# A two-layer graph kernel: all PSUM evictions go from ScalarE to VectorE, and the first layer fetches four tiles instead of three per two rounds row by row

## The chip, the cores and the metric

One core of one Trainium2 chip runs the kernel. The metric is the device time of one execution in microseconds (us); the time before is the median of three runs. The engines are called by the profile's names: PE is TensorE's matmul (PEld its weight loads), DVE is VectorE, ACT is ScalarE, POOL is GpSimd, SP is SyncE. PE, DVE and ACT compute; POOL issues indirect gathers; SP and ACT issue plain DMAs.

## The reference

Two graph layers and a layer norm. `x` has 12,500 nodes of 256 features, and there are 200,000 edges sorted by `dst`; hidden rows have 512 features.

```
h   = (1 + eps1) * x + segment_sum(x[src], dst)        # 256 wide
h   = relu(relu(h @ W1a + b1a) @ W1b + b1b)            # 512 wide
h   = (1 + eps2) * h + segment_sum(h[src], dst)        # 512 wide
out = relu(h @ W2a + b2a) @ W2b + b2b                  # 256 wide
result = layernorm(x + out)
```

## The kernel before

**Windows.** The edges are cut into 112 windows of 14 tiles of 128 edges (the last has 9). For one tile the kernel brings the 128 source rows into SBUF, builds a 128x128 one-hot matrix from `dst` and lets PE multiply the two, so that a window's 14 products add up in PSUM (`sum_ps`) to the segment sum of some 112 nodes. Four windows make a round (28 rounds for each layer), two windows a half (`h`): windows 0 and 1 of round `r` are added while PE multiplies the half that holds windows 2 and 3 of round `r-1`, and windows 2 and 3 while it multiplies the half with windows 0 and 1. An odd and an even round make a pair; a layer is a first round, 13 pairs and a last round.

**Layer 0 and layer 1.** Because W2a is linear, layer 0 multiplies its hidden rows by W2a at once and stores the result in DRAM (`hidden`); layer 1 sums rows of `hidden`, adds b2a, takes relu, multiplies by W2b, adds `resid` (the rows of `x`) and normalizes.

**How rows come in.** POOL gathers one tile with one indirect DMA (L567), tiles 12 and 13 of a window first, into a ring of four windows in layer 0 and of two windows in layer 1; it may reuse a slot when PE has summed that window's group (`groups_summed`) or, for tiles 12 and 13, when DVE has split it (`low_done`). A few tiles per pair, each tile 11 of its window, are listed in `FETCHED`: POOL leaves these out, and SP and ACT fetch the 128 rows with one plain DMA each (`fetch_rows`, L357 loads 20 row addresses at a time into registers, L367 issues), the first `SP_ROWS` rows by SP and the rest by ACT. `ACT_QUADS` says how many groups of four rows ACT issues at each of its places (`fetch_chunk`). `fetch_start` (L1117) is DVE's address calculation for the next pair's tile.

**Tiles 12 and 13** are split into a high and a low fp32r part: ACT writes the rounded rows to SBUF (`high`, L817) and to a PSUM bank (L820), DVE subtracts (`low`, L1079).

**Evictions.** In layer 0 a half goes through `z` transposed into `t_ps`, copied to `zT` (L828), times W1a in four blocks of `a_ps` with relu to `aT` (L837), times W1b in four blocks with relu to `hT` (L837 again), times W2a in two blocks of `b_ps` copied to `staged` (L847). In layer 1 the four transposed blocks of `z` get bias and relu on their way to `hT` (L831), and two `b_ps` blocks are read by DVE together with `resid` (L1045). All but the last of these are ACT's. `a_ps`, `t_ps` and `b_ps` have two banks, so PE may be two blocks ahead of whoever evicts.

**Order.** Each engine runs one list in program order; the order is written out by hand. PE in a half of layer 0 (window a, then window b): transposes, first product, part of a's sum, second product, part of a's sum, last product, rest of a's sum, the whole of b's sum. DVE per window: `low` of its tiles 12 and 13, 15 one-hot matrices for the next window (L983), then `z` (L1031) when PE has summed the window. ACT's half in layer 0 begins so:

```
def half_steps(h, j0, rd, stores_before, ends=False):
    copy_transposes(h)
    if layer == 0:
        relu_product(h, aT, b1a_s, 0)
        split_high(a, rd)
        ...
        relu_product(h, hT, b1b_s, MB)
```

Of the kernel before, what the change touches and what calls it, by code (L numbers as in the profile page):

```python
# [41 lines left out]
WINS = 4  # L42
# [26 lines left out]
FETCHED = (((ODD, 2), (EVEN, 1), (EVEN, 3)), ((ODD, 1), (ODD, 3), (EVEN, 1), (EVEN, 3)))  # L69
FETCH_T = TILES - 3  # L70
BUFFERS = max(len(f) for f in FETCHED)
STREAM = (((1, 0), (2, 0), (0, 1)), ((1, 0), (2, 0), (3, 0), (0, 1)))
LAST_TILES = -(-(N_EDGES - (N_WIN - 1) * SPACING) // P)
ROWS_SEM = 32
SP_ROWS = (84, 64)
SP_STEPS = 8
QUAD = 4
ACT_QUADS = (((1, 3, 1, 3), (1, 3, 1, 3), (1, 3, 1, 3), (1, 3, 1, 4)), ((7, 9),) * 4)
# [20 lines left out]
def build(nc, x, src, dst, src_tiles, dst_tiles, w1a, b1a, w1b, b1b, w2a, b2a, w2b, b2b, eps1, eps2, out):  # L99
    ctx = ExitStack()  # L100
    with ctx:
# [686 lines left out]
        def _(act):  # L788
# [11 lines left out]
            for layer in range(2):  # L800
# [22 lines left out]
                def copy_transposes(h):  # L823
                    before = steps_before(h, layer)
                    for k in range(T_STEPS[layer]):
                        act.wait_ge(t_ready, before + k + 1)
                        if layer == 0:
                            nc.scalar.activation(zT[:, :, :].rearrange("p k n -> p (k n)"), t_ps[:, 0, :], ACT.Copy  # L828
                                                 ).then_inc(t_read, 1)
                        else:  # L830
                            nc.scalar.activation(hT[:, k, :], t_ps[:, k % 2, 0:NODES_H], ACT.Relu,  # L831
                                                 bias=b2a_s[:, k:k + 1]).then_inc(t_read, 1)

                def relu_product(h, to, bias, done):
                    for m in range(MB):
                        act.wait_ge(a_ready, h * 2 * MB + done + m + 1)
                        nc.scalar.activation(to[:, m, :], a_ps[:, m % 2, 0:NODES_H], ACT.Relu,  # L837
                                             bias=bias[:, m:m + 1]).then_inc(a_read, 1)

                def copy_products(h, j0, r, between=None):  # L840
                    for j in range(HALF):
                        if j and between:
                            between()
                        if r is not None:
                            act.wait_ge(stored[j0 + j], stores(r))
                        act.wait_ge(b_ready, h * HALF + j + 1)
                        nc.scalar.activation(staged[:, j0 + j, :], b_ps[:, j, :], ACT.Copy).then_inc(b_read, 1)  # L847

# [17 lines left out]
                def half_steps(h, j0, rd, stores_before, ends=False):  # L866

                    a, b = 2 - j0, 3 - j0
                    steady = rd.kind in (ODD, EVEN)
                    q = (0 if rd.kind == ODD else 2) + (0 if j0 else 1)  # L870
                    copy_transposes(h)
                    if layer == 0:
                        relu_product(h, aT, b1a_s, 0)
                        split_high(a, rd)
                        if steady:
                            fetch_chunk(0, q, rd.pair, ends)
                        relu_product(h, hT, b1b_s, MB)
                        if steady:
                            fetch_chunk(1, q, rd.pair, ends)
                        copy_products(h, j0, stores_before,  # L880
                                      (lambda: fetch_chunk(2, q, rd.pair, ends)) if steady else None)
                        split_high(b, rd)
                        if steady:
                            fetch_chunk(3, q, rd.pair, ends)
                    else:
                        split_high(a, rd)
                        if steady:
                            fetch_chunk(0, q, rd.pair, ends)
                        deviation(h)
                        split_high(b, rd)  # L890
                        if steady:
                            fetch_chunk(1, q, rd.pair, ends)

                def round_halves(rd, ends=False):
                    half_steps(2 * rd.r - 1, 2, rd, rd.r - 1, ends)
                    half_steps(2 * rd.r, 0, rd, rd.r, ends)
# [4 lines left out]
                if layer == 0:  # L901
                    act.wait_ge(weights_in, 16 * 8)
                half_steps(2 * first.r, 0, first, None if layer == 0 else first.r)
# [6 lines left out]
                h = 2 * last.r + 1  # L910
                copy_transposes(h)
                if layer == 0:
                    relu_product(h, aT, b1a_s, 0)
                    relu_product(h, hT, b1b_s, MB)
                    copy_products(h, 2, last.r)
                else:
                    deviation(h)

        @block_ctx.vector
        def _(dve):  # L920
# [67 lines left out]
            for layer in range(2):  # L988
# [109 lines left out]
                def sums(rd, j, reused=True, result=None, normal=None):  # L1098

                    r = rd.r  # L1100
                    w = r * WINS + j
# [4 lines left out]
                    if layer and result:  # L1106
                        result_half(*result)
                    if layer and normal:
                        normalize_half(*normal)
# [73 lines left out]
```

## Time and profile before

| | before |
|---|---|
| median of three runs | 3890.94 us (3888.61 to 3894.24) |
| the profiled execution: its own time / its span | 3902.54 us / 3900.8 us |
| PE, POOL, DVE, ACT busy | 90%, 74%, 33%, 20% of the span |
| gathers by POOL: layer 0 / layer 1 | 1524 / 1511 |
| single-row DMAs: SP / ACT | 6712 / 4936 |
| granted TensorE clock, mean | 0.964 of full speed |

The span is from the first to the last instruction on the core; 1.74 us of the execution's own time lie outside it. A busy share counts an instruction from its start to its end. It does not count POOL's work between two gathers, nor the time in which ACT or SP hand out DMAs, so a POOL of 74% and an ACT of 20% can still be full.

### The profile page before, as it was taken

Reading aid. Unit: us, or ns where it says so; the run is one execution under the profiler, and the core shown is the slowest. Engines: PE = TensorE matmul, PEld = TensorE weight load, DVE = VectorE, ACT = ScalarE, POOL = GpSimd, SP = SyncE. Lnnn points to the kernel's source line nnn. Section 1 sums busy time; section 2 is a strip of 40 time slices with the busy share of each in tenths; the row PEclk is TensorE's granted clock in tenths of the full one; section 3 lists DMA queues with packets and bytes.
Section 4 is the critical chain, followed back from the end, with each engine's and each line's share of the span. In section 5 each row is a group of like instructions: output and inputs, shape, how many; then the busy total and the mean of one; then the engine's idle time right before and its main releaser. Section 6 shows DMA issues by size and latency. Waiting matters only on the chain.

```text
span 3900.8 us, 68963 instructions
## 1 busy us (share of the span) xinstructions
PE 3497.1 (90%) x12080; PEld 2200.5 (56%) x12080; DVE 1296.8 (33%) x4877; ACT 765.7 (20%) x1564; POOL 2896.0 (74%) x3044
## 2 busy tenths in 40 slices
PE   5999999899999999999979999989898998998898
PEld 4766766666666666666634444444444444444444
DVE  3222222222222222222234444344343443443343
ACT  1222222222222222222211111111111111111111
POOL 7777777777777777777577777777777777777774
PEclk9999999999999999999989999999999999999999
DMA  5444444444444444444378888888878887887885
GB/s 153 135 132 137 130 136 130 134 130 129 135 129 136 128 136 130 128 135 128 101 232 242 241 259 242 256 243 242 256 242 257 242 255 235 241 257 240 256 243 167
DMA packets 318999, 729.04 MB, mean 187 GB/s; under 512 B 87565, under 2 KB 136280, under 8 KB 318610
## 3 DMA queue, kind: packets, MB, share of 16 engines
q0 software_dynamic: 194032, 596.05, 51.7%
q1 hardware_dynamic: 110976, 118.12, 9.2%
q10 hardware_dynamic: 13602, 11.57, 1.0%
q14 instruction: 375, 3.07, 0.2%
q8 instruction: 14, 0.23, 0.0%
HBM read 681.42 MB, written 44.04 MB: 186 GB/s over the span
## 4 chain that ended last, share of the span: by engine, by line
POOL 32%; PE 31%; issue 15%; ACTq 9%; DMA 6%; SPq 3%; DVE 2%; ACT 1%; POOLq 1%; DVEq 0%
POOL rows L567 32%; PE sum_ps L681 18%; ACTq L367 7%; PE b_ps L747 5%; DMA resid<-in_x 4%; PE a_ps L722 3%; PE sum_ps L694 2%; ACTq L357 2%; PE t_ps L711 1%; SPq L410 1%; DMA rows<-hidden,src_idx 1%; PE b_ps L745 1%; PE sum_ps L666 1%; SPq L367 1%; DVE z L1031 1%
## 5 line engine op out<-in xcount | busy, mean ns | idle before, releaser
L681 PE MATMUL sum_ps<-rows,onehot 128*128 128x256 f32 (+1 forms) x5182 | 1836.5, 500 | 116.2 <-DMA rows<-in_x,src_idx 82.4
L567 POOL DMA_INDIRECT rows<-hidden,src_idx x1511 | 1440.4, 953 | 500.8 <-issue 461.9
L567 POOL DMA_INDIRECT rows<-in_x,src_idx x1524 | 1454.2, 954 | 467.9 <-issue 459.1
L681 PEld LDWEIGHTS sum_ps<-rows,onehot 128*128 128x128 f32 x5182 | 981.3, 195 | 853.1 <-issue 565.8
L983 DVE TENSOR_SCALAR onehot<-iota,dst_rel 128x128 fp32r<-128x128 f32 x3360 | 695.2, 299 | 8.0
L1031 DVE SCALAR_TENSOR_TENSOR z<-own,own_scale,sum_ps 128x256 f32<-128x256 f32 (+1 forms) x224 | 137.4, 614 | 1533.9 <-PE sum_ps L694 1525.6
L722 PE MATMUL a_ps<-aT,w1b_s 128*128 128x256 f32 x1792 | 396.0, 379 | 0.6 <-ACT aT L837 0.6
L747 PE MATMUL b_ps<-w2a_s,hT 128*128 128x512 f32 x896 | 393.8, 593 | 0.6 <-ACT hT L837 0.6
L722 PEld LDWEIGHTS a_ps<-aT,w1b_s 128*128 128x128 f32 x1792 | 341.2, 190 | 46.4 <-ACT aT L837 1.0
L711 PE MATMUL t_ps<-ident,z 128*128 128x128 f32 x672 | 128.9, 316 | 203.9 <-ACT hT L831 123.4
L747 PEld LDWEIGHTS b_ps<-w2a_s,hT 128*128 128x128 f32 x896 | 170.6, 190 | 190.9 <-issue 187.2
L831 ACT ACTIVATE hT<-t_ps,b2a_s 128x256 f32<-128x256 f32 x224 | 95.3, 471 | 906.1 <-PE t_ps L711 516.0
L1079 DVE TENSOR_TENSOR low<-rows,a_ps 128x512 fp32r<-128x512 f32 x222 | 148.6, 685 | 322.8 <-ACT a_ps L820 322.8
L722 PE MATMUL a_ps<-zT,w1a_s 128*128 128x256 f32 x896 | 221.2, 403 | 38.5 <-ACT zT L828 38.5
L747 PE MATMUL b_ps<-w2b_s,hT 128*128 128x256 f32 x896 | 226.7, 397 | 0.0
L711 PEld LDWEIGHTS t_ps<-ident,z 128*128 128x128 f32 x672 | 77.2, 153 | 261.3 <-ACT hT L831 142.1
L694 PE MATMUL sum_ps<-high,onehot 128*128 128x256 f32 (+1 forms) x444 | 215.2, 495 | 2.7 <-DVE low L1079 2.7
L722 PEld LDWEIGHTS a_ps<-zT,w1a_s 128*128 128x128 f32 x896 | 169.8, 200 | 81.7 <-ACT zT L828 52.8
L817 ACT ACTIVATE high<-rows 128x512 fp32r<-128x512 f32 x333 | 206.5, 620 | 27.7 <-DMA rows<-hidden,src_idx 27.4
L1079 DVE TENSOR_TENSOR low<-rows,t_ps 128x512 fp32r<-128x512 f32 x111 | 75.8, 683 | 381.9 <-ACT t_ps L820 381.8
L747 PEld LDWEIGHTS b_ps<-w2b_s,hT 128*128 128x128 f32 x896 | 163.5, 192 | 55.3 <-issue 37.4
L837 ACT ACTIVATE hT<-a_ps,b1b_s 128x256 f32<-128x256 f32 x224 | 106.0, 473 | 336.7 <-PE a_ps L722 336.7
(72 smaller groups left out, 1519.1 us busy)
## 6 DMA issues: line engine op xcount, KB each, us to landing
fetched<-hidden SPq DMA_DIRECT2D x3392, 2.0 KB
fetched<-in_x SPq DMA_DIRECT2D x3320, 1.0 KB
fetched<-hidden ACTq DMA_DIRECT2D x3264, 2.0 KB
hidden<-staged SPq DMA_DIRECT2D x112, 256.0 KB, 2.3
own<-hidden SPq DMA_DIRECT2D x112, 256.0 KB
fetched<-in_x ACTq DMA_DIRECT2D x1672, 1.0 KB
rows<-in_x,src_idx POOLq DMA_INDIRECT x1524, 2.8
rows<-hidden,src_idx POOLq DMA_INDIRECT x1511, 6.2
```

The costliest lines, as they stand in the source:

```text
L367: eng.dma_start(fetched[p:p + 1, b, 0:F_TAB[layer]].bitcast(U8), flat[bass.ds(at, row)].rearrange("(o b) -> o b", o=1)).then_inc(fetch_lan ...
L567: pool.indirect_dma_start(out=rows_at(layer, j, t, t + 1), out_offset=None, in_=table[layer][0:N_NODES, :], in_offset=bass.IndirectOffsetO ...
L681: mm = nc.tensor.matmul(into, onehot[:, j % 2, 1 + t, :].bitcast(F32), tile, start=(t == 0 and not shared), stop=(cut_short and t == LAST_ ...
L694: mm = nc.tensor.matmul(into, onehot[:, j % 2, 1 + t, :], part(tile, layer, j, t, t + 1), start=False, stop=last)
L711: mm = nc.tensor.transpose(into[:, j * P:(j + 1) * P], z[:, j0 + j, k * P:(k + 1) * P], ident[:, :])
L722: mm = nc.tensor.matmul(a_ps[:, m % 2, 0:NODES_H], w[:, k, m * P:(m + 1) * P], inT[:, k, :], start=(k == 0), stop=(k == blocks - 1))
L747: mm = nc.tensor.matmul(into, hT[:, k, j * P:(j + 1) * P], w_last[layer][:, k, :], start=(k == 0 and layer == 0), stop=(k == MB - 1))
L817: nc.scalar.activation(part(high, layer, j, t0, t1).rearrange(form, t=t1 - t0), here, ACT.Copy).then_inc(high_done, 1)
L837: nc.scalar.activation(to[:, m, :], a_ps[:, m % 2, 0:NODES_H], ACT.Relu, bias=bias[:, m:m + 1]).then_inc(a_read, 1)
L983: nc.vector.tensor_scalar(onehot[:, slot, t, :], iota[:, :], dst_rel[:, slot, t:t + 1], None, ALU.is_equal).then_inc(onehot_built, 1)
L1031: nc.vector.scalar_tensor_tensor(out=z[:, j, 0:F], in0=own[:, j, 0:F], scalar=own_scale[:, layer:layer + 1], in1=sum_ps[:, j % 2, 0:F], op ...
L1079: nc.vector.tensor_tensor(part(low, layer, j, t0, t1).rearrange(form, t=t1 - t0), rows_at(layer, j, t0, t1).rearrange(form, t=t1 - t0), hi ...
```

## The change

ACT loses every eviction: it keeps the split (`split_high`), the square root of the layer norm (`deviation`) and the single-row DMAs. DVE gets the evictions, as copies and as add-then-max with the bias, in a new order `half_work`: the transposes' and the first product's evictions first, then `low` and the one-hot matrices (`ready_sum`), then the second product's, then the copies of the last product, then `z`. Layer 0 now has the `FETCHED` list of layer 1: four tiles in a pair and not three. SP takes 60 rows of each fetched tile (before 84 in layer 0 and 64 in layer 1), ACT 68 (before 44 and 64), in two chunks of 32 and 36 rows a half in both layers. In the diff `half_steps` is in ACT's program, `relu_product` and `half_work` are in DVE's.

```diff
-FETCHED = (((ODD, 2), (EVEN, 1), (EVEN, 3)), ((ODD, 1), (ODD, 3), (EVEN, 1), (EVEN, 3)))
+FETCHED = (((ODD, 1), (ODD, 3), (EVEN, 1), (EVEN, 3)),) * 2
-STREAM = (((1, 0), (2, 0), (0, 1)), ((1, 0), (2, 0), (3, 0), (0, 1)))
+STREAM = (((1, 0), (2, 0), (3, 0), (0, 1)),) * 2
-SP_ROWS = (84, 64)
+SP_ROWS = (60, 60)
-ACT_QUADS = (((1, 3, 1, 3), (1, 3, 1, 3), (1, 3, 1, 3), (1, 3, 1, 4)), ((7, 9),) * 4)
+ACT_QUADS = (((8, 9),) * 4,) * 2
...
                 def half_steps(h, j0, rd, ends=False):
-                    copy_transposes(h)
-                    if layer == 0:
-                        relu_product(h, aT, b1a_s, 0)
...
+                    split_high(a, rd)
+                    if steady:
+                        fetch_chunk(0, q, rd.pair, ends)
+                    if layer:
                         deviation(h)
+                    split_high(b, rd)
+                    if steady:
+                        fetch_chunk(1, q, rd.pair, ends)
...
+                def relu_product(h, to, bias, done):
+                    for m in range(MB):
+                        dve.wait_ge(a_ready, h * 2 * MB + done + m + 1)
+                        nc.vector.tensor_scalar(to[:, m, :], a_ps[:, m % 2, 0:NODES_H], bias[:, m:m + 1], 0.0,
+                                                ALU.add, ALU.max).then_inc(a_read, 1)
...
+                def half_work(h, j0, rd, stores_before, reused=True):
+                    a, b = 2 - j0, 3 - j0
+                    copy_transposes(h)
+                    if layer == 0:
+                        relu_product(h, aT, b1a_s, 0)
+                        ready_sum(rd, a, reused)
+                        relu_product(h, hT, b1b_s, MB)
+                        copy_products(h, j0, stores_before)
+                    else:
+                        ready_sum(rd, a, reused)
+                        result_half(h, j0, stores_before, resid_batches(rd.r))
+                    window_z(rd.r * WINS + a, a, rd.r, reused)
+                    ready_sum(rd, b, reused)
+                    if layer:
+                        normalize_half(h, j0)
+                    window_z(rd.r * WINS + b, b, rd.r, reused)
```

DVE in layer 0, in the loop over pairs, for one window before the change (between two `z`); rows that only set a register or wait are printed as REGISTER_ALU and ISA:

```order
L1079 TENSOR_TENSOR low<-rows,t_ps 128x512
L979 ISA
L979 TENSOR_SCALAR dst_rel<-dst_idx,base_all 128x15
L981 REGISTER_ALU
L983 TENSOR_SCALAR onehot<-iota,dst_rel 128x128 x15
L1027 REGISTER_ALU
L1031 SCALAR_TENSOR_TENSOR z<-own,own_scale,sum_ps 128x256
```

The same place after the change (the first two of these rows end the second of two windows; then a half's first window begins, from the last `aT` to the first `hT`; L1056 is the copy of the transposes, L1065 the relu, L935 the one-hot matrices):

```order
L1104 TENSOR_SCALAR fetch_at<-fetch_idx 1x128
L1054 REGISTER_ALU
L1056 COPY zT<-t_ps 128x512
...
L1065 TENSOR_SCALAR aT<-a_ps,b1a_s 128x256
L1030 REGISTER_ALU
L1031 TENSOR_TENSOR low<-rows,t_ps 128x512
...
L935 TENSOR_SCALAR onehot<-iota,dst_rel 128x128 x15
L1064 REGISTER_ALU
L1065 TENSOR_SCALAR hT<-a_ps,b1b_s 128x256
```

So 11 evictions a half now stand in DVE's list, and `low`, which waits for ACT's split, and the 15 one-hot matrices stand between the fourth `aT` and the first `hT`.

ACT in the same loop before the change, from a split to the next half's first eviction:

```order
L817 ACTIVATE high<-rows 128x512
L819 REGISTER_ALU
L820 ACTIVATE t_ps<-rows 128x512
L357 TENSOR_LOAD fetch_at
L367 DMA fetched<-in_x 1x1024 x12
L826 REGISTER_ALU
L828 ACTIVATE zT<-t_ps 128x512
L836 ISA
L837 ACTIVATE aT<-a_ps,b1a_s 128x256
```

And after it, where nothing but splits and rows is left:

```order
L817 ACTIVATE high<-rows 128x512
L819 REGISTER_ALU
L820 ACTIVATE t_ps<-rows 128x512
L357 TENSOR_LOAD fetch_at
L367 DMA fetched<-in_x 1x1024 x20
L357 TENSOR_LOAD fetch_at
L367 DMA fetched<-in_x 1x1024 x16
L810 ISA
L811 REGISTER_ALU
```

Twelve rows stood behind the split of a half's second window, now thirty-six do, and the next split stands behind them.

## Rows read from the trace of the kernel before

**Rows 1.** The page's chain that ended last, by engine.

```profile
POOL 32%; PE 31%; issue 15%; ACTq 9%; DMA 6%; SPq 3%; DVE 2%; ACT 1%; POOLq 1%; DVEq 0%
```

**Rows 2.** Windows: length, busy of PE, PEld, DVE, ACT, POOL, then PEclk, DMA share, GB/s.

```profile
1000.00:1500.00 500.00, 458.51 (x1865) 342.05 (x1864) 132.55 (x546) 110.76 (x219) 378.96 (x398) 0.97 0.45 131
2500.00:3000.00 500.00, 444.23 (x1266) 231.26 (x1265) 204.12 (x725) 85.25 (x182) 378.89 (x397) 0.95 0.81 247
```

**Rows 3.** Timeline of POOL, first and last gather of each layer: start, length, ..., idle before.

```profile
5.76 1.16 POOL L567 DMA_INDIRECT rows<-in_x,src_idx  x1 [3.65 <-DMA src_idx<-in_src_tiles]
...
1923.25 0.95 POOL L567 DMA_INDIRECT rows<-in_x,src_idx  x1 [0.30 <-issue]
1956.95 0.94 POOL L567 DMA_INDIRECT rows<-hidden,src_idx  x1 [32.75 <-issue]
...
3864.48 0.95 POOL L567 DMA_INDIRECT rows<-hidden,src_idx  x1 [0.30 <-issue]
```

**Rows 4.** The page's groups of the gathers: busy us, mean ns | idle before, releasers.

```profile
L567 POOL DMA_INDIRECT rows<-hidden,src_idx x1511 | 1440.4, 953 | 500.8 <-issue 461.9
L567 POOL DMA_INDIRECT rows<-in_x,src_idx x1524 | 1454.2, 954 | 467.9 <-issue 459.1
```

**Rows 5.** Waits, POOL for PE: us in total, times, longest us.

```profile
POOL rows L567 <- PE sum_ps L681: 28.8, 72, 3.6
```

**Rows 6.** Timeline of PE, first product of two halves early in layer 0.

```profile
62.76 3.72 PE L722 MATMUL a_ps<-zT,w1a_s 128*128 128x256 f32 x16 [0.74 <-ACT zT L828]
...
93.96 3.72 PE L722 MATMUL a_ps<-zT,w1a_s 128*128 128x256 f32 x16 [0.69 <-ACT zT L828]
```

**Rows 7.** Timeline of one half in the middle of layer 0, all engines.

```profile
1006.96 0.48 DVE L1031 SCALAR_TENSOR_TENSOR z<-own,own_scale,sum_ps 128x256 f32<-128x256 f32 x1 [4.55 <-PE sum_ps L694]
...
1012.60 0.47 ACT L837 ACTIVATE aT<-a_ps,b1a_s 128x256 f32<-128x256 f32 x1 [0.39 <-PE a_ps L722]
...
1014.12 0.69 DVE L1079 TENSOR_TENSOR low<-rows,t_ps 128x512 fp32r<-128x512 f32 x1 [6.55 <-ACT t_ps L820]
...
1014.36 7.07 PE L722 MATMUL a_ps<-aT,w1b_s 128*128 128x256 f32 x32
...
1014.99 3.04 DVE L983 TENSOR_SCALAR onehot<-iota,dst_rel 128x128 fp32r<-128x128 f32 x15
...
1016.40 1.06 POOL L567 DMA_INDIRECT rows<-in_x,src_idx  x1 [0.30 <-issue]
...
1030.56 0.62 ACT L817 ACTIVATE high<-rows 128x512 fp32r<-128x512 f32 x1
...
1031.70 5.63 ACTq L367 DMA_DIRECT2D fetched<-in_x  x16
```

**Rows 8.** Waits, PE for ACT at the transposes of layer 1.

```profile
PE t_ps L711 <- ACT hT L831: 123.4, 56, 7.8
```

**Rows 9.** Timeline of the end of one half in layer 1.

```profile
2948.81 0.42 DVE L1045 TENSOR_TENSOR staged<-b_ps,resid 128x256 f32<-128x256 f32 x1 [12.02 <-DMA resid<-in_x]
...
2953.54 13.39 ACTq L367 DMA_DIRECT2D fetched<-hidden  x36
...
2967.57 1.12 PE L711 MATMUL t_ps<-ident,z 128*128 128x128 f32 x4 [7.10 <-ACT hT L831]
```

**Rows 10.** Timeline, layer 1: a window's last gather, its `z`, part of the last sum, the last `z`.

```profile
2026.37 0.94 POOL L567 DMA_INDIRECT rows<-hidden,src_idx  x1 [0.30 <-issue]
...
2032.15 0.75 DVE L1031 SCALAR_TENSOR_TENSOR z<-own,own_scale,sum_ps 128x512 f32<-128x512 f32 x1 [9.41 <-PE sum_ps L694]
...
3879.51 3.60 PE L681 MATMUL sum_ps<-rows,onehot 128*128 128x512 f32 x8
...
3883.15 0.75 DVE L1031 SCALAR_TENSOR_TENSOR z<-own,own_scale,sum_ps 128x512 f32<-128x512 f32 x1 [6.41 <-PE sum_ps L681]
```

**Rows 11.** Groups by line: busy us, mean ns of one, idle before by releaser.

```profile
L1045 DVE TENSOR_TENSOR staged<-b_ps,resid 128x256 f32<-128x256 f32 x112 | 47.5, 424 | 267.0 <-DMA resid<-in_x 187.3 <-PE b_ps L747 70.8 <-issue 4.9
L828 ACT ACTIVATE zT<-t_ps 128x512 f32<-128x512 f32 x56 | 33.4, 597 | 577.7 <-PE t_ps L711 577.7
```

More of the change, by code:

```diff
@@ L821, in split_high @@
                                              ).then_inc(high_done, 1)
[L823 to L826, printed above, removed]
-                        if layer == 0:
[L828 to L847, printed above, removed]
                 def deviation(h):
@@ L900, in _ @@
                     split_high(j, first)
-                if layer == 0:
-                    act.wait_ge(weights_in, 16 * 8)
-                half_steps(2 * first.r, 0, first, None if layer == 0 else first.r)
+                half_steps(2 * first.r, 0, first)
                 with act.Fori(0, PAIRS - 1) as i:
@@ L909, in _ @@
                 round_halves(last)
[L910 to L917, printed above, removed]
+                if layer:
+                    deviation(2 * last.r + 1)
         @block_ctx.vector
@@ L1138, in _ @@
                     fetch_start(b, 0)
-                for j in range(WINS):
-                    sums(first, j, reused=(layer == 1),
-                         result=(2 * first.r, 0, first.r, resid_batches(first.r)) if j == HALF else None,
-                         normal=(2 * first.r, 0) if j == HALF + 1 else None)
+                for j in range(HALF):
+                    ready_sum(first, j, layer == 1)
+                    window_z(first.r * WINS + j, j, first.r, layer == 1)
+                if layer == 0:
+                    dve.wait_ge(weights_in, 16 * 8)
+                half_work(2 * first.r, 0, first, None if layer == 0 else first.r, layer == 1)
                 with dve.Fori(0, PAIRS - 1) as i:
                     for rd in pair_rounds(layer, i):
-                        round_sums(rd, ends=False)
+                        round_work(rd, ends=False)
                 for rd in pair_rounds(layer, PAIRS - 1):
-                    round_sums(rd)
-                round_sums(last)
-                if layer:
-                    result_half(2 * last.r + 1, 2, last.r, 16 * N_WIN)
-                    normalize_half(2 * last.r + 1, 2)
+                    round_work(rd)
+                round_work(last)
+                h = 2 * last.r + 1
+                copy_transposes(h)
+                if layer == 0:
+                    relu_product(h, aT, b1a_s, 0)
+                    relu_product(h, hT, b1b_s, MB)
+                    copy_products(h, 2, last.r)
+                else:
+                    result_half(h, 2, last.r, 16 * N_WIN)
+                    normalize_half(h, 2)
 _INS = ['x', 'src', 'dst', 'src_tiles', 'dst_tiles', 'L0_gnn_W1a', 'L0_gnn_b1a', 'L0_gnn_W1b', 'L0_gnn_b1b', 'L0_gnn_W2a',
```

78 lines of the change are left out of this document (32 added, 46 removed).

## The prediction

> **What bounds it now.** I began with the page's chain that ended last: POOL and PE stand beside each other in it, 32% and 31%, with 15% "issue" [rows 1]. Such a mean says only that the stages differ, so I went to POOL's own list, since the change takes work from it. In layer 0 it starts its first gather at 5.76 and the last of 1524 at 1923.25 [rows 3, 4]: 1917.5/1523 = 1.259 us for each. A gather is busy 0.954, and the idle time before one is 467.9/1524 = 0.31 on average [rows 4], 0.30 in the single rows [rows 3]; I listed all gaps of layer 0 and found none above 0.4. So POOL never waits there, and layer 0 lasts as long as its gathers. In layer 1 1511 gathers take 1907.5, or 1.263 each [rows 3, 4]. There POOL is held by PE 72 times, 28.8 us in all [rows 5]; 72 usual gaps of 0.30 are 21.6 of that, so 7.2 us are real waiting for ring slots. Without them the pace is (1907.5 - 7.2)/1510 = 1.258, that of layer 0, though the DMA engines are busy 0.81 of the time against 0.45 [rows 2]. The pace is therefore POOL's own and not the DMA engines'.
>
> PE is not far behind. Early in layer 0, while rows lie ready, one half follows the other at 93.96 - 62.76 = 31.2 us [rows 6]. A half without a fetched tile is 28 gathers and a half with one 27, so in layer 1 POOL needs 27 x 1.259 = 34.0. PE has 2.8 us of slack in such a half.
>
> In layer 1 PE loses more than that in places: it waits 123.4 us in 56 halves for ACT to evict the transposes, up to 7.8 in one [rows 8]. The rows behind it read as a chain: `resid` lands 12.02 us late, DVE finishes the layer norm's variance late, ACT does its square root late and only then issues 36 rows for 13.39 us, until 2966.9; the transposes stand finished in PSUM meanwhile, and PE goes on at 2967.57 after 7.10 us [rows 9]. This costs POOL little, as the 7.2 us show, but PE falls behind: in the first round `z` starts 2032.15 - 2026.37 = 5.8 us after its window's last gather, at the end 3883.15 - 3864.48 = 18.7 [rows 10, 3]. That lag is paid in full behind the last gather.
>
> **The change, part by part.**
>
> *One more fetched tile in layer 0.* 13 pairs, one gather less in each: 13 x 1.259 = **16.4 us**. Layer 1 keeps its 1511.
>
> *The rows that replace it.* ACT issues 68 of 128 rows for each of four tiles in a pair where it issued 44 for each of three. Nearest prices: 13.39/36 = 0.372 us in layer 1 [rows 9] and 5.63/16 = 0.352 in layer 0 [rows 7]. I take 0.372: 68 rows are 25.3 us a half. With two splits of 1.14 (from 1030.56 to the first row issue at 1031.70 [rows 7]) ACT's half in layer 0 is 27.6 us of 34.0, so it fits with 6.4 to spare, and costs nothing. In layer 1 it loses four evictions and gains four rows. SP's rows go down in both layers (240 for 252 and 256 in a pair).
>
> *DVE evicts in layer 0.* What counts is whether the new list makes PE wait more than its 2.8 us. The half of [rows 7]: `z` ends at 1007.44, the fourth `aT` at 1013.07. Now DVE has `low` and the one-hot matrices ahead of the first `hT`, which took from 1014.12 to 1018.03 [rows 7], 3.9: 1013.07 + 3.9 = 1017.0. The second product starts at 1014.36 and has four blocks in 7.07, 1.75 each, so block 0 is ready at 1016.2 and block 2 needs its bank at 1017.9. DVE empties it by 1017.0 + 0.42 = 1017.4 (the 0.42 follows): 0.5 before it is missed. This needs ACT's split before 1013.1. The split needs tiles 12 and 13 of the window, which POOL gathers around the previous `z`, and an ACT that is through with its 36 rows; by the 6.4 us to spare it waits for the tiles and not they for it. So no stall, and if `low` came late, the first 0.5 + 2.8 = 3.3 us would be covered by the slack.
>
> *The evictions themselves.* No row shows DVE doing them. The nearest from PSUM are 0.424 us for 256 columns [rows 11] and 0.69 for 512 (`low` [rows 7]); ACT takes 0.47 [rows 7] and 0.597 [rows 11]. One gets some 0.05 shorter, the other 0.09 longer. They lie beside POOL's gathers everywhere but in the last half of each layer, where four stand in series in layer 0 (`zT`, the last `aT`, the last `hT`, the last copy: 2 x 0.09 - 2 x 0.05 = 0.1 longer) and two in layer 1 (0.1 shorter). I count 0.
>
> The Trainium skill speaks against moving them: its page "VectorE: DVE Perf Modes", section "The TRN2 errata", gives a read from PSUM 120 + N cycles at 0.96 GHz on VectorE and 172 + N at 1.2 GHz on ScalarE, by an estimate from that 392 against 357 ns for 256 columns and 658 against 570 for 512. The four in series would then cost 0.25 us more, not 0.1; the rows agree for 512 columns and not for 256.
>
> *DVE beside POOL.* The gather at 1016.40, beside DVE's one-hot matrices, takes 1.06 [rows 7] where 0.95 is usual [rows 3]. With half as much for a second gather beside the same batch that is 0.16 us for 3.04 of DVE's work, 0.05 for each us. If evictions disturb POOL as matrices do, then 11 evictions a half (about 5.5 us) cost 0.28 x 56 = 15 us in layer 0 and four (1.7 us) 5 in layer 1. The lower bound is 0: the matrices are read from SBUF and evictions from PSUM, and no row shows a gather slowed by an instruction that reads PSUM. I take 0, as I found the slower gathers beside the matrices alone, and keep 20 for the range.
>
> *Layer 1.* The transposes' evictions stand first in DVE's half, right behind `z` and one address calculation, so PE no longer waits for ACT's 36 rows. What is late next is the split, and DVE with it: in [rows 9] ACT was free 6.5 us behind the finished transposes (2966.93 against 2967.57 - 7.10 = 2960.47). But `low` is wanted only when PE has added the window's other 12 tiles, and 24 matmuls at 3.60/8 [rows 10] are 10.8 us even without the last product that stands among them. PE's mean half over [rows 10] is (3883.15 - 2032.15)/54 = 34.3 us; less 123.4/56 = 2.2 that is 32.1, under POOL's 34.0. So PE follows the gathers to the end with the first round's lag or little more: I take 7 (5.8 the least; 18.7 if nothing improves), **11.7 us** less, and the ring waits of **7.2 us** go.
>
> **Sum.** 16.4 + 7.2 + 11.7 = 35.3 us. The profiled execution took 3902.5 by its own time (span 3900.8), so 3867.2 in its terms. It stands 11.6 us above the median of the three runs; from 3890.9 the same gain gives 3855.6, and I predict **3856**.
>
> **Rivals.**
>
> *Layer 1 gives nothing* (3890.9 - 16.4 = 3874.5): PE's wait for ACT turns into one for DVE, because DVE itself waits for `resid` and then for ACT's split, with the next evictions behind both. For it: the 12.02 us wait stays where it is. Against it: although that addition came only at 2948.81, the next half's first transposes stood finished at 2960.47 [rows 9], 11.7 us later; behind it DVE had room.
>
> *Slower: ACT becomes the bound of layer 0.* Place: the split behind 36 rows; DVE's `low` waits for it, the first `hT` behind `low`, PE behind that. It decides from (34.0 - 2.3)/68 = 0.466 us for a row. At 0.50 a half takes 36.3 us against 1917.5/56 = 34.2 before, and 52 halves lose 109; with layer 1's 18.9 gained the time is about 3981. For it: SP and ACT now both issue nearly all the time in layer 0. Against it: they do so in layer 1 at 0.372.
>
> *The bytes remain* (3890.9 - 18.9 = 3872): rows moved from POOL to ACT and SP cost as much as gathers, so 16.4 is lost. Against it: 1.259 and 1.258 us at 0.45 and 0.81 DMA share. The Trainium skill has the rule behind this, in "Trainium Kernel Development and Optimization", section "Key Constraints": queues of SP, ACT and POOL share the same 16 DMA engines, so that several issuers save only issue time. By the rows issue time is just what POOL is short of.
>
> *POOL slowed by DVE's evictions*: 3855.6 + 20 = 3876.
>
> **Numbers.** Forecast 0.62; layer 1 gives nothing 0.12; the bytes remain 0.05; POOL slowed 0.05; two of the last three together, near 3890, 0.04; slower 0.12. About 0.2% (8 us) is what a measurement can tell from no change. All but the last two are faster: 0.84; same 0.04; slower 0.12. The forecast's own range is 3848 (lag 5.8, and the runs' spread of 5.6) to 3864; the range that leaves out no more than 2 in 10 is 3847 to 3877.
>
> **What would show it.** Layer 0: 1511 gathers, still 1.26 us from start to start with no gap above 0.4, the layer's last gather some 16 us earlier. Layer 1: no PE wait of several us at the transposes, POOL's waits for PE at 0.30 each, the last `z` some 7 us behind the last gather. No `hT` in layer 0 that holds PE over 1 us. I am wrong if the pace of gathers rises, if ACT's rows take over 0.46 us each in layer 0, or if PE's waits reappear behind DVE.

## The result and the profile after

| | before | after |
|---|---|---|
| median, same chip | 3891.4 us (3888.6 to 3894.2, 4 runs) | 3863.6 us (3862.0 to 3866.9, 4 runs) |
| ratio to before, 95% interval | | 0.9929 (0.9917 to 0.9941) |
| profiled execution, its time | 3902.5 us | 3862.55 us |

The change gains 0.0071 x 3891.4 = 27.6 us, by the interval 23 to 32. A sum of 35.3 was forecast. The profiled pair differs by 40.0 us, more than the medians do; a second profile of the kernel before, below, shows how much two executions of one kernel differ.

The page's chain by engine, which answers to [rows 1]:

```profile
PE 39%; POOL 28%; issue 13%; DMA 8%; SPq 5%; DVE 4%; ACTq 2%; ACT 1%; POOLq 0%; DVEq 0%
```

ACTq is down from 9% to 2%: ScalarE's row issues hardly stand in front of anything TensorE waits for any more. The windows of [rows 2], now:

```profile
1000.00:1500.00 500.00, 459.91 (x1884) 344.74 (x1885) 215.06 (x700) 33.39 (x60) 378.87 (x398) 0.98 0.46 133
2500.00:3000.00 500.00, 460.78 (x1284) 231.60 (x1283) 230.99 (x783) 65.25 (x131) 378.89 (x398) 0.96 0.82 250
```

DVE works 215 us of 500 in layer 0 where it worked 133, and POOL issues as many gathers as before, 398. POOL's first and last gathers of each layer ([rows 3]), and the page's groups ([rows 4]):

```profile
5.57 1.16 POOL L567 DMA_INDIRECT rows<-in_x,src_idx  x1 [3.46 <-DMA src_idx<-in_src_tiles]
...
1906.15 0.95 POOL L567 DMA_INDIRECT rows<-in_x,src_idx  x1 [0.30 <-issue]
1936.61 0.94 POOL L567 DMA_INDIRECT rows<-hidden,src_idx  x1 [29.51 <-issue]
...
3836.68 0.94 POOL L567 DMA_INDIRECT rows<-hidden,src_idx  x1 [0.30 <-issue]
```

```profile
L567 POOL DMA_INDIRECT rows<-hidden,src_idx x1511 | 1440.3, 953 | 490.2 <-issue 473.1
L567 POOL DMA_INDIRECT rows<-in_x,src_idx x1511 | 1440.8, 954 | 464.2 <-issue 451.6
```

Layer 0: 1900.6 us for 1510 steps of 1.259, against 1917.5 for 1523, with no gap above 0.4. Layer 1: 1900.1 us against 1907.5. The last `z`, [rows 10] before:

```profile
3842.27 0.75 DVE L983 SCALAR_TENSOR_TENSOR z<-own,own_scale,sum_ps 128x512 f32<-128x512 f32 x1 [6.40 <-PE sum_ps L681]
```

It starts 5.6 us behind the last gather, where it was 18.7. So the 40.0 us of the pair are: first gather 0.2 earlier, layer 0's gathers 16.9, the way from layer to layer 3.2 (33.70 to 30.46), layer 1's gathers 7.5, the lag at the end 13.1, and 0.9 given back behind it.

The waits that answer to [rows 5, 8], and two new ones (columns as there):

```profile
DVE staged L997 <- DMA resid<-in_x: 307.0, 27, 16.9
...
PE a_ps L722 <- DVE zT L1056: 67.2, 56, 3.2
...
PE t_ps L711 <- DVE hT L1059: 46.4, 55, 3.3
...
POOL rows L567 <- PE sum_ps L681: 15.2, 50, 0.3
```

TensorE's wait at layer 1's transposes is 46.4 where it was 123.4, and POOL waits for TensorE only its usual 0.30. VectorE's wait for `resid` has grown to 307.0.

### The profile page after: what moved, and what is told of

The parts are those of the page before. It is cut to its first block, busy times and chain, and to the rows that moved or that the text cites. A ratio compares the mean times of both kernels' runs of the same rounds, so it can differ in the third digit from the quotient of the medians.

```text
span 3860.8 us, 72316 instructions
## 1 busy us (share of the span) xinstructions
PE 3495.9 (91%) x12080; PEld 2187.8 (57%) x12080; DVE 1715.5 (44%) x5730; ACT 377.1 (10%) x724; POOL 2882.5 (75%) x3031
## 4 chain that ended last, share of the span: by engine, by line
PE 39%; POOL 28%; issue 13%; DMA 8%; SPq 5%; DVE 4%; ACTq 2%; ACT 1%; POOLq 0%; DVEq 0%
POOL rows L567 28%; PE sum_ps L681 19%; PE a_ps L722 9%; PE b_ps L747 7%; DMA resid<-in_x 5%; DMA rows<-hidden,src_idx 2%; PE sum_ps L694 2%; SPq L367 2%; SPq L410 2%; DMA rows<-in_x,src_idx 1%; ACTq L367 1%; PE t_ps L711 1%; PE sum_ps L666 1%; DVE z L983 1%; PE b_ps L745 1%
## 5 line engine op out<-in xcount | busy, mean ns | idle before, releaser
L681 PEld LDWEIGHTS sum_ps<-rows,onehot 128*128 128x128 f32 x5156 | 964.2, 193 | 836.2 <-issue 483.4
L935 DVE TENSOR_SCALAR onehot<-iota,dst_rel 128x128 fp32r<-128x128 f32 x3360 | 694.9, 299 | 8.8 <-issue 0.7
L722 PE MATMUL a_ps<-zT,w1a_s 128*128 128x256 f32 x896 | 234.6, 421 | 67.2 <-DVE zT L1056 67.2
L1073 DVE COPY staged<-b_ps 128x512 f32<-128x512 f32 x112 | 77.5, 692 | 415.0 <-PE b_ps L747 415.0
L722 PEld LDWEIGHTS a_ps<-zT,w1a_s 128*128 128x128 f32 x896 | 178.4, 211 | 114.3 <-DVE zT L1056 80.6
L997 DVE TENSOR_TENSOR staged<-b_ps,resid 128x256 f32<-128x256 f32 x112 | 47.2, 422 | 334.0 <-DMA resid<-in_x 307.0
L1065 DVE TENSOR_SCALAR hT<-a_ps,b1b_s 128x256 f32<-128x256 f32 x224 | 107.8, 481 | 179.4 <-PE a_ps L722 178.7
```

The lines of the kernel that those rows point to most:

```text
L681: mm = nc.tensor.matmul(into, onehot[:, j % 2, 1 + t, :].bitcast(F32), tile, start=(t == 0 and not shared), stop=(cut_short and t == LAST_ ...
L722: mm = nc.tensor.matmul(a_ps[:, m % 2, 0:NODES_H], w[:, k, m * P:(m + 1) * P], inT[:, k, :], start=(k == 0), stop=(k == blocks - 1))
L935: nc.vector.tensor_scalar(onehot[:, slot, t, :], iota[:, :], dst_rel[:, slot, t:t + 1], None, ALU.is_equal).then_inc(onehot_built, 1)
L1065: nc.vector.tensor_scalar(to[:, m, :], a_ps[:, m % 2, 0:NODES_H], bias[:, m:m + 1], 0.0, ALU.add, ALU.max).then_inc(a_read, 1)
```

## The experiments

The ratio of each kernel is to the kernel before on the same chip, with a 95% interval.

**The evictions alone** (the changed kernel, layer 0 with the three fetched tiles of before):

```
-FETCHED = (((ODD, 1), (ODD, 3), (EVEN, 1), (EVEN, 3)),) * 2
+FETCHED = (((ODD, 2), (EVEN, 1), (EVEN, 3)), ((ODD, 1), (ODD, 3), (EVEN, 1), (EVEN, 3)))
...
-SP_ROWS = (60, 60)
+SP_ROWS = (84, 60)
-ACT_QUADS = (((8, 9),) * 4,) * 2
+ACT_QUADS = (((4, 4), (4, 4), (4, 4), (4, 5)), ((8, 9),) * 4)
```

> The evictions and ACT's two chunks as in the change, but layer 0 keeps its three fetched tiles in a pair (84 rows of each by SP, 44 by ACT). Theory (POOL's gathers bound layer 0, PE's lag is paid at the end of layer 1): layer 0 has 1524 gathers at 1.26 us again and lasts as before; what is gained is layer 1's ring waits and end lag alone, so the time is 16.4 us above the change's 3863.6, about 3880. Rival (the moved evictions gain in layer 0 by themselves, and the tile little): within 5 us of the change. Rival (the moved evictions give nothing, all is the tile): about 3891.

Measured: 0.9981 (0.9972 to 0.9990), 7.4 us. The last `z` came 5.8 us behind the last gather, as forecast, and no ring wait was left, yet the gain is less than half of the 18.9 us given to layer 1. The profiled execution is the fastest of the 12, though, 3874.25 us where their median is 3891.61, so where the usual execution of this kernel spends its time is not shown. What is left for the tile is 0.9981 - 0.9929 = 0.0052, 20 us, or 19 beside the second comparison of the changed kernel (0.9932, below).

**The tile alone** (the kernel before, layer 0 with four tiles, SyncE 64 rows of each and ScalarE 64, evictions still on ScalarE):

```
-SP_ROWS = (84, 64)
+SP_ROWS = (64, 64)
-ACT_QUADS = (((1, 3, 1, 3), (1, 3, 1, 3), (1, 3, 1, 3), (1, 3, 1, 4)), ((7, 9),) * 4)
+ACT_QUADS = (((2, 6, 2, 6),) * 4, ((7, 9),) * 4)
```

> The kernel before with the fourth tile of layer 0 alone: 64 rows by SP and 64 by ACT of each tile, ACT keeps all evictions and hands out its rows in four chunks of 8, 24, 8 and 24 a half. Theory: POOL's 13 gathers less are worth 16.4 us as long as PE's extra waits in a half stay under 2.8 us: about 3875. Rival (the tile needs the moved evictions, since ACT's longer chunks now stand ahead of the evictions in layer 0 and PE waits for them): 3885 or more, with waits of PE for ACT of several us in layer 0.

Measured: 1.0951 (1.0936 to 1.0966), some 370 us slower. The first expectation fell altogether. The timeline of ScalarE in the middle of layer 0:

```profile
1001.32 8.74 ACTq L367 DMA_DIRECT2D fetched<-in_x  x24
1010.17 0.60 ACT L828 ACTIVATE zT<-t_ps 128x512 f32<-128x512 f32 x1 [9.14 <-issue]
...
1027.60 9.07 ACTq L367 DMA_DIRECT2D fetched<-in_x  x24
1036.80 0.60 ACT L847 ACTIVATE staged<-b_ps 128x512 f32<-128x512 f32 x1 [10.25 <-issue]
```

and the waits of TensorE and POOL:

```profile
PE a_ps L722 <- ACT zT L828: 283.9, 56, 8.7
...
POOL rows L567 <- PE sum_ps L694: 185.1, 67, 3.9
POOL rows L567 <- DVE low L1079: 177.1, 103, 5.4
```

ScalarE's list is one line of work: rows, then an eviction that had been ready since long, then a wait for the next product. Its 64 rows (some 23 us) do not lie beside its evictions and splits and the waits for TensorE among them (some 18 us in all) but behind them, which makes a half of 41.0 us (1001.32 to the same rows at 1042.34) where POOL needs 34; 52 halves of 6.8 us more are the 355 us that POOL waits. With the rows shared out in this way the fourth tile is to be had only when the evictions have left ScalarE: the two halves of the change are not a sum, and 7.4 + 20 is right in that order alone.

**Layer 1's transposes back on ScalarE** (the changed kernel; in layer 1 `copy_transposes` stands at the head of ScalarE's half again):

```
                 def half_steps(h, j0, rd, ends=False):
 ...
+                    if layer:
+                        copy_transposes(h)
                     split_high(a, rd)
```

> The change, but in layer 1 ACT evicts the transposes again, ahead of its splits, as before. Theory (layer 1's gain is PE no longer waiting for ACT's 36 rows): PE's wait for ACT at the transposes returns to over 100 us, the last z stands some 15 to 19 us behind the last gather again, POOL waits for PE a few us, and the time is 10 to 19 us above the change, 3874 to 3882. Rival (layer 1's gain has another cause, such as SP's fewer rows): within 4 us of the change.

Measured: 0.9951 (0.9937 to 0.9964). Beside 0.9929 that is 8.6 us for the evictions of layer 1, beside 0.9932 (below) 7.4: less than the 10 to 19 expected, and by the intervals the first difference is just clear of noise and the second is not. TensorE waits 106.7 us for `hT` again, POOL 3.5 us for ring slots, and the last `z` comes 3852.14 - 3838.87 = 13.3 us behind the last gather. A steadier sign than the last window is the middle of the layer: over windows 41 to 72 of layer 1 the median distance from a window's last gather to its `z` is 19.6 us here, 21.2 and 19.1 in two profiles of the kernel before, 12.8 and 12.2 in two of the changed kernel.

**The kernel before, profiled once more.**

> The kernel before once more, for a second profile. The first profiled execution took 3902.5, 11.6 us above the median of its runs. Theory: PE's lag at the end of layer 1 and the ring waits differ from execution to execution, so this profile ends near 3891 with a smaller lag (7 to 15 us instead of 18.7) and the pace of gathers unchanged at 1.259. Rival: profiling itself costs the 11 us, and the second profile shows 3902 and the same lag.

Measured: 3897.67 us. That is not near 3891, but 15 other runs of this kernel on the same chip have a median of 3899.3, so it was not profiling that cost the 11 us. Last gather and last `z`, from two timelines:

```profile
3868.00 0.95 POOL L567 DMA_INDIRECT rows<-hidden,src_idx  x1 [0.30 <-issue]
...
3880.22 0.75 DVE L1031 SCALAR_TENSOR_TENSOR z<-own,own_scale,sum_ps 128x512 f32<-128x512 f32 x1 [6.39 <-PE sum_ps L681]
```

12.2 us of lag, not 18.7, and none of POOL's waits in layer 1 is over 0.4, with TensorE's wait for `hT` as long as ever (122.0 us). So the lag and the ring waits of [rows 5, 10] were those of one execution. This is where the forecast was too large. The pace of the gathers did not stay at 1.259, as expected: layer 0's took from 5.55 to 1929.08, 1.263 each, 6.0 us more than in the first profile, and layer 1's 1.262. The page's group, beside [rows 4]:

```profile
L567 POOL DMA_INDIRECT rows<-in_x,src_idx x1524 | 1459.6, 958 | 468.3 <-issue 460.9
```

Gathers with no instruction of VectorE beside them took 948 ns on average where they took 945 in the first profile.

**The changed kernel again**, on the chip of the next three.

> The changed kernel as it is, on the same chip as the three that run beside it. Theory (POOL's gather issue is the bound, and the first profiles were fair for the changed kernel): 0.993 of the kernel before, first to last gather of layer 0 1900 us and of layer 1 1900 us, last z 5 to 7 us behind the last gather. Rival (the gain of the first comparison was in part the state of that chip): 0.995 to 0.998, as the kernel with the evictions alone had it on its chip.

Measured: 0.9932 (0.9913 to 0.9950). The gain holds, 26.5 us. Layer 0's gathers take 1899.2 us and layer 1's 1898.4, as expected. Last gather and last `z`:

```profile
3837.44 0.95 POOL L567 DMA_INDIRECT rows<-hidden,src_idx  x1 [0.30 <-issue]
...
3844.77 0.75 DVE L983 SCALAR_TENSOR_TENSOR z<-own,own_scale,sum_ps 128x512 f32<-128x512 f32 x1 [6.27 <-PE sum_ps L681]
```

The lag is 7.3, so in this kernel too it differs between executions (5.6 above).

**A fifth fetched tile in layer 0** (the changed kernel):

```
+FETCHED = (((ODD, 1), (ODD, 3), (EVEN, 1), (EVEN, 2), (EVEN, 3)), ((ODD, 1), (ODD, 3), (EVEN, 1), (EVEN, 3)))
+SP_ROWS = (64, 60)
+ACT_QUADS = (((10, 10),) * 4, ((8, 9),) * 4)
```

> The changed kernel with a fifth fetched tile per pair of rounds in layer 0: 640 single rows per pair, 320 issued by SyncE and 320 by ScalarE. Theory (POOL bounds layer 0 and each tile taken from it is worth 13 x 1.2585 = 16.4 us as long as the row issuers keep up): ScalarE's half is 80 rows x 0.36 = 28.8 us and two splits of about 1.7 us, 32.2 us, against a half of 33.7 us, so it still fits: 3847 against a kernel before of 3891, a ratio of 0.989, and layer 0 has 1498 gathers without a gap. Rival (the margin of 1.5 us per half is eaten by ScalarE's waits for tiles, or SyncE's 320 rows x 0.38 = 122 us of a pair of 134.7 do not fit between its waits for stores): waits of POOL of at least 1 us per half, 52 halves, so 0.1 us lost for each 0.1 gained or more: a ratio of 0.993 to 1.01, with POOL waiting in layer 0 for sum_ps or low.

Measured: 1.0555 (1.0537 to 1.0574); the rival, and far beyond its range. SyncE's timeline over one round of layer 0, from the store of a window to the same store a round later:

```profile
976.46 0.35 SPq L429 DMA_DIRECT2D hidden<-staged  x1
978.67 14.59 SPq L367 DMA_DIRECT2D fetched<-in_x  x40
...
1051.84 2.31 SPq L410 DMA_DIRECT2D own<-in_x  x4
...
1055.62 0.36 SPq L429 DMA_DIRECT2D hidden<-staged  x1
```

A round takes 79.2 us there and 67.9 of POOL's gathers. The 160 rows are some 59 us of it (14.59/40 = 0.365 each); the other 20 go to loads of addresses between the pieces (1.9 us from the end of the first store to the first row), to stores and to the loads of `own` and of indices, which stand behind the rows. VectorE waits 354.4 us for `own`, and POOL waits 6 to 13 us in 23 of the rounds, 232 us in all, eight times for `src_idx` by the profile. ScalarE was about full as well, by an estimate: 160 rows in pieces of 40, 15.5 us each on average, and four splits of 1.7 are some 69 us of a round. With 120 rows SyncE's round would be 79.2 - 40 x 0.365 = 64.6, an estimate too, so the change leaves SyncE about 3 us of room in a round.

**`resid` loaded earlier** (the changed kernel; SyncE issues layer 1's `resid` ahead of `own`):

```
+                    if layer:
+                        load_nodes(resid, F_OUT, x, range(HALF, HALF + WINS), nodes[HALF:], resid_loaded)
                     own_load(nodes[WINS:], layer)
```

> The changed kernel with resid of layer 1 loaded ahead of own, and not behind the store of the round before. Theory (layer 1 is bound by POOL, and what DVE waits for resid only lengthens the distance between gather and z): VectorE's wait for resid falls from 307 us to under 60, the distance in the middle of layer 1 falls from 8 to 14 us to 5 to 7, and the time stays: 0.9925 to 0.993. Rival (a round of layer 1 is set by TensorE's two halves of 68 to 69 us, beside 67.95 us of gathers): 27 rounds gain 0.5 to 1 us each, a ratio of 0.986 to 0.990.

Measured: 0.9919 (0.9901 to 0.9938), beside 0.9932 with overlapping intervals: it beats the kernel before, and against the changed kernel nothing can be told. The wait for `resid` is gone, which is the point to see, from 307.0 to

```profile
DVE staged L997 <- DMA resid<-in_x: 5.2, 2, 3.1
```

and the time does not follow, since POOL's gathers go on at 1.257 us in either case. Over layer 1 the distance from gather to `z` was up to 26 us without and up to 17 with the edit, and in its middle 12.2 and 10.9 in the median, not the 5 to 7 expected.

**As many matrices again** (the changed kernel; VectorE writes 15 matrices into a spare tile in two waits of each half. The output does not depend on them):

```
+                def spare_matrices():
+                    for t in range(1 + TILES):
+                        nc.vector.tensor_scalar(spare[:, t, :], iota[:, :], own_scale[:, layer:layer + 1], None,
+                                                ALU.is_equal)
```

> The changed kernel with as many one-hot matrices again, written by VectorE into a spare tile that nothing reads, 15 in each of two waits of a half, 3.03 us in a wait of 4 to 5 us in layer 0. Theory (the gathers that take longer than 0.975 us do so because VectorE writes matrices in SBUF at the same time: 11 to 17 us in each layer): another 11 to 17 us per layer, 22 to 34 in all, a ratio of 0.9985 to 1.0015, and about twice as many gathers above 0.975 us. Rival (the two only fall together in time, and VectorE has room): no more slow gathers, 0.993 to 0.994. A third case is that the 3.03 us reach TensorE: then POOL waits for sum_ps or low.

Measured: 1.0077 (1.0061 to 1.0093), 57 us over the changed kernel on the same chip; all three cases missed the size. By profiles 58.9: layer 0's gathers take 8.4 us more, layer 1's 6.1, and 45.3 stand between the layers. The last gather and last `z` of layer 0 and the first gather of layer 1:

```profile
1913.23 0.95 POOL L568 DMA_INDIRECT rows<-in_x,src_idx  x1 [0.30 <-issue]
...
1965.88 0.48 DVE L984 SCALAR_TENSOR_TENSOR z<-own,own_scale,sum_ps 128x256 f32<-128x256 f32 x1
...
1992.86 0.94 POOL L568 DMA_INDIRECT rows<-hidden,src_idx  x1 [78.68 <-issue]
```

The lag is 52.7 us where it was 8.9. It grew by 43.8/54 = 0.8 us in a half: POOL ran ahead in the ring of four windows without waiting once, and the debt is paid at the layer's end. In its quick halves two `z` come 26.9 and 7.3 us after the one before, 34.2 together, which is the 31.2 of [rows 6] and the 3.03 added: the slack of layer 0, put at 2.8, was used up and a little more. The gathers above 0.975 us rose from 113 to 203 in layer 0 and from 122 to 189 in layer 1; nearly all lie beside matrices, 124 and 123 of them beside the spare ones.

**One instruction for 15 matrices** (the changed kernel):

```
-                for t in range(1 + TILES):
-                    nc.vector.tensor_scalar(onehot[:, slot, t, :], iota[:, :], dst_rel[:, slot, t:t + 1], None,
-                                            ALU.is_equal).then_inc(onehot_built, 1)
+                nc.vector.tensor_tensor(onehot[:, slot, :, :], iota[:, :].unsqueeze(1).to_broadcast(many),
+                                        dst_rel[:, slot, :].unsqueeze(2).to_broadcast(many),
+                                        ALU.is_equal).then_inc(onehot_built, 1 + TILES)
```

> The changed kernel with the 15 one-hot matrices of a window made by one tensor_tensor of VectorE (iota and dst_rel, both repeated by strides of zero) in place of 15 tensor_scalar. Theory (what slows the gathers is this one kind of instruction, tensor_scalar from SBUF to SBUF in float32, and not VectorE's writing as such): 1920 elements at the 1.07 ns per column by which 256 columns of tensor_scalar take longer than 128 are about 2.1 us for 3.03, the 12 to 14 us of excess of the gathers in each layer fall to 4 or less, the pace goes from 1.2575 to about 1.251, and the time to 3869 - 2 x 9 = 3851, a ratio of 0.988 to 0.989. Rival (any write of matrices beside a gather slows it): the excess falls only with VectorE's time, by a third: 0.991 to 0.992. Rival (two inputs from SBUF hold POOL for the whole instruction): a gather beside it takes up to 2 us longer, 224 x 1 to 2 us, a ratio of 1.05 or more.

Measured: 1.0541 (1.0526 to 1.0555), the last rival. VectorE's part is shorter, 2.16 us for 3.03, and the gather beside it pays:

```profile
1811.74 0.95 POOL L567 DMA_INDIRECT rows<-in_x,src_idx  x1 [0.30 <-issue]
1811.86 2.16 DVE L935 TENSOR_TENSOR onehot<-iota,dst_rel 128x1920 fp32r<-128x1920 f32 x1
1812.99 1.85 POOL L567 DMA_INDIRECT rows<-in_x,src_idx  x1 [0.30 <-issue]
```

Of 3022 gathers 223 take more than 1.1 us, about one for each of 224 matrix instructions, and together they are 266 us too long, 1.19 each. All 223 began while a matrix instruction ran, and they end 0.81 to 0.93 us behind its end, however early in it they began; the 181 gathers that were under way already when one began took 0.94 to 0.96, as usual. With `resid` earlier as well:

> The same with resid of layer 1 loaded ahead of own as well. Theory: as with one instruction alone, and the last z some 2 us closer behind the last gather: 0.9875 to 0.9885. Rival: with a faster POOL, 27 x 1.251 = 33.8 us a half, TensorE becomes the bound of layer 1, whose halves took 68 to 69 us for two where resid came late; then it gains here over the kernel without the earlier resid by 5 us or more.

Measured: 1.0536 (1.0522 to 1.0550), the same; what was asked there, at a faster pace of gathers, could not be seen, since the pace became slower.

**The kernel before with `resid` earlier** (the edit shown above):

> The kernel before with resid of layer 1 loaded ahead of own, nothing else. Question: could what the change gained in layer 1 have been had without moving evictions? Theory (TensorE's wait at the transposes comes from ScalarE's place behind the late layer norm): the wait for hT falls from 122 us to under 40, the last z comes 6 to 8 us behind the last gather where it was 12 to 19, a ratio of 0.997 to 0.9985. Rival (it comes from the row issues that stand ahead of the evictions on ScalarE, whenever resid comes): the wait stays over 100 us, and the ratio is 1.000.

Measured: 0.9968 (0.9956 to 0.9980), 12.5 us. Last gather and last `z`:

```profile
3856.63 0.95 POOL L567 DMA_INDIRECT rows<-hidden,src_idx  x1 [0.30 <-issue]
...
3861.90 0.75 DVE L1031 SCALAR_TENSOR_TENSOR z<-own,own_scale,sum_ps 128x512 f32<-128x512 f32 x1 [6.39 <-PE sum_ps L681]
```

The lag is 5.3 with ScalarE evicting, and the distance in the middle of layer 1 is 11.9 in the median, although TensorE still waits 81.2 us for `hT`. Neither expectation had that. What stays of the wait does not come from the rows in front: 28 or 36 rows stand ahead of the evictions in 51 of the 56 halves, and all but 11 of the 56 waits are under 1 us. The 11 are 65.7 us together, one for each time that ScalarE's loop over pairs begins again. One of them:

```profile
2969.87 13.56 ACTq L367 DMA_DIRECT2D fetched<-hidden  x36
...
2983.73 0.66 PE L711 MATMUL t_ps<-ident,z 128*128 128x128 f32 x4 [0.84 <-DVE z L1031]
...
2989.70 0.84 ACT L831 ACTIVATE hT<-t_ps,b2a_s 128x256 f32<-128x256 f32 x2 [20.32 <-issue]
...
2990.22 1.11 PE L711 MATMUL t_ps<-ident,z 128*128 128x128 f32 x4 [5.84 <-ACT hT L831]
```

The rows are issued by 2983.43, the first transposes are finished at 2984.39, and ScalarE evicts them at 2989.70. In the profile of the kernel before 24 waits are longer than 1 us, 112.1 us together: 11 of them stand at this place, 49 us, and the other 13, 63 us, are gone with the late `resid`. With these 13 gone TensorE no longer falls behind. The lag is 7 us of the 12.5 (from the 12.2 of the second profile of before); for the rest I have no place that differs by more than executions of one kernel do. What the change gains in layer 1 is thus to be had by this one move, too.

## Why the prediction was right, point by point

It forecast 3856 and the range 3847 to 3877; 3863.6 was measured. The bound and the places of the gain were right, one term was too large, and with it the order of the terms: layer 1 was put above the tile and gives less.

*POOL's pace* held: 1.259 in layer 0 and 1.258 in layer 1, at a DMA share of 0.46 and 0.82. With it the rivals "the bytes remain" and "POOL slowed by DVE's evictions" fell.

*One more tile, 16.4*: 16.9 in layer 0's gathers of the profiled pair, 19 to 20 by the ratios.

*The rows*: cost nothing, as said, but the room was smaller. A half of ScalarE in the middle of layer 0:

```profile
999.84 0.63 ACT L817 ACTIVATE high<-rows 128x512 fp32r<-128x512 f32 x1 [15.75 <-DMA rows<-in_x,src_idx]
...
1001.61 12.25 ACTq L367 DMA_DIRECT2D fetched<-in_x  x32
1016.45 0.63 ACT L817 ACTIVATE high<-rows 128x512 fp32r<-128x512 f32 x1 [15.49 <-DMA rows<-in_x,src_idx]
...
1018.36 13.30 ACTq L367 DMA_DIRECT2D fetched<-in_x  x36
```

The price was right: 68 rows take 25.6 us, 0.376 each where 0.372 was taken. But a split holds the rows up for 1.77 and 1.91 us, not 1.14, so the half is 29.2 of 33.9 and the room 4.7, not 6.4. The price from which ScalarE decides, 0.466, was not reached; the fifth tile shows another wall a few us away, SyncE's round. I had not worked out that round at all.

*DVE evicts in layer 0*: the margin of 0.5 us came out. The timeline of the half that answers to [rows 7] (the view ends at 1010, in the middle of the product):

```profile
1004.41 0.48 DVE L1065 TENSOR_SCALAR aT<-a_ps,b1a_s 128x256 f32<-128x256 f32 x1 [0.38 <-PE a_ps L722]
...
1004.82 0.68 DVE L1031 TENSOR_TENSOR low<-rows,t_ps 128x512 fp32r<-128x512 f32 x1
...
1006.18 4.05 PE L722 MATMUL a_ps<-aT,w1b_s 128*128 128x256 f32 x18
...
1008.26 1.07 POOL L567 DMA_INDIRECT rows<-in_x,src_idx  x1 [0.30 <-issue]
1008.62 0.47 DVE L1065 TENSOR_SCALAR hT<-a_ps,b1b_s 128x256 f32<-128x256 f32 x1
```

The first `hT` ends 1009.09 - 1006.18 = 2.9 us after the product began, and its bank is missed at 2 x 1.75 = 3.5. What I did not see is `zT`: TensorE waits 67.2 us for it, 38.5 before, and VectorE is held 30.0 us ahead of it by the 11 times at which VectorE is at the end of its loop over pairs, told below. The slack hides it.

*The evictions themselves, 0*: no row had shown them, and the nearest rows gave 0.42 and 0.69 us. VectorE takes 0.48 and 0.69:

```profile
L1065 DVE TENSOR_SCALAR aT<-a_ps,b1a_s 128x256 f32<-128x256 f32 x224 | 108.3, 484 | 158.6 <-PE a_ps L722 156.6 <-issue 2.0
...
L1073 DVE COPY staged<-b_ps 128x512 f32<-128x512 f32 x112 | 77.5, 692 | 415.0 <-PE b_ps L747 415.0
```

So 256 columns cost about what ScalarE's 0.47 did and 512 cost 0.09 more; only the few at the end of a layer could show in the time, and nothing there is large enough to be seen.

*Layer 1, 11.7 + 7.2*: **this is the mis-sized term.** The mechanism was right in the main: the evictions left the place behind the rows, the ring waits are gone, and the lag ends at 5.6 and 7.3 where 7 was taken. But 18.7 and 7.2 were read from one execution, the one that I knew to stand 11.6 us above the median; another gave 12.2 and 0. With the changed kernel's 5.6 and 7.3 the term is 5 to 7 by that second one. The runs give 7.4 (evictions alone) and 7.4 to 8.6 (layer 1's put back), each with several us of noise. With 16.4 that is 21 to 25 us, against 26.5 and 27.6 measured, whose intervals are 20 to 34 and 23 to 32. That the profiled time stood above the median was told, and only the level was corrected by it; the gain that is read from such an execution should have been cut as well. Two things were not in the forecast. Of TensorE's long waits for ScalarE 11 in 24 came where ScalarE's loop begins again and not from `resid` and the rows. And the pace of the gathers was taken as fixed: it was 1.259 and 1.263 in layer 0 of two profiles of the kernel before, 1.259 and 1.258 in two of the changed one, which is up to 8 us in that layer; whether the change has a part in that is not shown.

*The rival "layer 1 gives nothing"* was half right in its mechanism: VectorE does wait for `resid`, longer than before, and the last experiment shows that this wait was at the root of the lag. It fell as a forecast, since 7 to 9 us came.

## What to carry to other kernels

Size a lag or a ring wait from more than one execution: where a bound engine runs ahead of the others in a ring, the lag at the end is the sum of many small overruns and differs by half from run to run, and the pace of the bound engine itself moved by 0.3%, 6 us of a layer. Look at the single waits before you name their cause: nearly half of TensorE's long waits for ScalarE came from ScalarE's loop, not from its rows. When work is to be added to an engine that also evicts, add up its list in series, waits included; about as many rows were free on an engine that waits for no product and cost 370 us on one that does. And an engine that is 44% busy still has a price if its instructions stand beside the bound engine's: try one form before it is used 224 times.

## What the runs showed of the hardware

*VectorE beside POOL's gathers.* I found no gather slowed by an eviction from PSUM: in layer 0 of the changed kernel 525 gathers have evictions and nothing else of VectorE beside them and take 0.945 us on average, as the 452 with nothing beside them do. A fit of the gathers' lengths to what lay beside them gives the matrices (from SBUF to SBUF) 0.02 to 0.03 us for each us of overlap. One instruction with two inputs in SBUF holds a gather back for 1.19 us on average. The Trainium skill has this in "SBUF — State Buffer", section "Who interferes with whom": a VectorE instruction with two SBUF inputs contends with a GpSimd instruction that reads SBUF, and one of the two then stands still until the other is done; the gather of 1.85 us above agrees, and so do the other 222, which all end within 1 us of the matrix instruction's end. The same page lets an instruction with one SBUF input, such as the matrices' `tensor_scalar`, contend only in a mode that uses two ports; no run here shows whether they run in it.

*The end of a loop.* Timeline of the changed kernel where the loop over pairs begins again, after the last address calculation of a pair:

```profile
897.62 0.21 DVE L1104 TENSOR_SCALAR fetch_at<-fetch_idx 1x128 int32<-1x128 int32 x1
...
900.50 0.69 DVE L1056 COPY zT<-t_ps 128x512 f32<-128x512 f32 x1 [2.67 <-issue]
...
901.25 3.35 PE L722 MATMUL a_ps<-zT,w1a_s 128*128 128x256 f32 x7 [2.83 <-DVE zT L1056]
```

VectorE stands for 2.7 us with the transposes ready (3.3 at most in layer 1), 11 times in each layer, and TensorE with it; in layer 1 these 11 are 31.9 of TensorE's 46.4 us of waiting. In the kernel before, this place on VectorE had no eviction behind it, but ScalarE had one behind its own, and stood there longer: the waits of 4.4 to 8.0 us shown with `resid` earlier. VectorE's stop delays no gather here, as TensorE has 2.8 us to spare in a half. That it is the loop's jump is read from the place, 11 times in a loop of 12 passes. One run made for another question speaks for it: one instruction for 15 matrices leaves some 190 instructions of VectorE in a pair of layer 0 where there were some 290, and there the stop is gone, in both layers. TensorE's waits for `zT` in that run, 0.9 us at the longest where 3.2 was:

```profile
PE a_ps L722 <- DVE zT L1057: 43.9, 56, 0.9
```

How long a loop may be before its jump costs this was not tested.
